# Narrow reciprocal roots as GpSimd powers, wide ones on VectorE in two pieces, side stages respaced, layer 1's scores in pairs

**Profiler page.** How to read it: one execution, slowest core, us unless ns; L and a number is a source line. 1 busy time by engine, 2 the same in 40 slices (tenths; PEclk the granted TensorE clock), 3 DMA queues, 4 the chain that set the end, 5 groups by cost and what they waited for, 6 DMA issues and landing times.

```text
span 1178.1 us, 16413 instructions
## 1 busy us (share of the span) xinstructions
PE 945.5 (80%) x6192; PEld 570.6 (48%) x6192; DVE 602.3 (51%) x1483; ACT 499.6 (42%) x1008; POOL 314.5 (27%) x538
## 2 busy tenths in 40 slices
PE   2845768878798888988799888988888888988857
PEld 1625535534545455554556455554555453544434
DVE  2544565565753566465663566455653574245021
ACT  1314215245445444444445445454445343524524
POOL 4203104213412232133412232133412220311311
PEclk9576657676789776986788776986789767857959
DMA  4000000000000000000000000000000000000000
GB/s 138 1 9 1 1 9 2 1 1 10 1 1 1 19 1 1 2 10 10 1 1 2 19 1 1 1 11 1 1 1 2 10 1 0 11 1 1 10 1 10
DMA packets 13726, 9.05 MB, mean 8 GB/s; under 512 B 2128, under 2 KB 13136, under 8 KB 13648
## 3 DMA queue, kind: packets, MB, share of 16 engines
q1 hardware_dynamic: 13648, 8.00, 2.3%
HBM read 5.64 MB, written 2.10 MB: 7 GB/s over the span
## 4 chain that ended last, share of the span: by engine, by line
PE 64%; DVE 25%; ACT 5%; issue 4%; POOL 1%; DMA 0%; SPq 0%; POOLq 0%; ACTq 0%; DVEq 0%
PE side L456 13%; PE side L343 9%; PE outs L394 7%; DVE mneg L852 7%; PE side L444 6%; PE scores L374 6%; PE maxima L356 5%; PE side L492 4%; PE side L414 4%; PE maxima L359 4%; PE outs L432 3%; PE side L439 3%; ACT p L637 2%; DVE hB L993 2%; DVE p L862 2%
## 5 line engine op out<-in xcount | busy, mean ns | idle before, releaser
L852 DVE TENSOR_REDUCE mneg<-maxima 128x2 f32<-128x256 f32 (+3 forms) x256 | 211.2, 825 | 321.3 <-PE maxima L359 319.6
L637 ACT ACTIVATE p<-scores 128x1024 f32<-128x1024 f32 (+3 forms) x256 | 180.1, 704 | 188.7 <-PE scores L374 187.5
L1079 POOL TENSOR_SCALAR_AFFINE_SELECT p<-p 128x256 f32<-128x256 f32 x256 | 106.9, 417 | 526.9 <-ACT p L637 526.8
L356 PE MATMUL maxima<-ks,qs 24*128 24x384 f32 (+3 forms) x512 | 110.8, 429 | 102.0 <-DVE mneg L852 101.7
L374 PE MATMUL scores<-qs,ks 25*128 25x256 f32 (+3 forms) x512 | 129.0, 501 | 20.5 <-ACT p L637 18.2
L356 PEld LDWEIGHTS maxima<-ks,qs 24*128 24x128 f32 x512 | 61.5, 237 | 131.5 <-DVE mneg L852 128.5
L394 PE MATMUL outs<-p,v2x 128*32 128x512 f32 (+3 forms) x1024 | 115.2, 587 | 1.0 <-POOL p L1079 1.0
L374 PEld LDWEIGHTS scores<-qs,ks 25*128 25x128 f32 x512 | 57.1, 219 | 100.0 <-issue 60.6
L359 PE MATMUL maxima<-negb,idb 128*128 128x128 bf16 x512 | 85.2, 258 | 0.0
L1087 POOL TENSOR_SCALAR_AFFINE_SELECT p<-p 128x512 f32<-128x512 f32 x64 | 41.0, 641 | 165.3 <-ACT p L646 165.3
L414 PE MATMUL side<-qs,ks 24*128 24x128 f32 x512 | 58.9, 334 | 23.7 <-DVE p L862 20.6
(11 more groups left out here) (169 smaller groups left out, 1528.0 us busy)
## 6 DMA issues: line engine op xcount, KB each, us to landing
x_in<-x_dram SPq DMA_DIRECT2D x8, 256.0 KB, 2.9
qs<-mT SPq DMA_DIRECT2D x128, 2.0 KB
out_dram<-yout SPq DMA_DIRECT2D x8, 256.0 KB, 2.3
sb_t_cos<-t_cos_dram SPq DMA_DIRECT2D x1, 512.0 KB, 4.8
sb_t_sin<-t_sin_dram SPq DMA_DIRECT2D x1, 512.0 KB, 5.0
sb_w_l<-w_l_dram SPq DMA_DIRECT2D x2, 256.0 KB
sb_w_qkv<-w_qkv_dram SPq DMA_DIRECT2D x2, 192.0 KB, 3.6
sb_w_u<-w_u_dram SPq DMA_DIRECT2D x3, 128.0 KB
```

The costliest lines, as they stand in the source:

```text
L356: nc.tensor.matmul(mb[:, i, 0:n + 128], qs[rows, b % 2, g, n:n + 128], ks[rows, b % 2, g, 0:n + 128], start=True, stop=False, skip_group_c ...
L637: A_(p2[kt][:, 2 * hp:2 * hp + 2, :], eb[:, :, 0:n], ACT.Exp, scale=float(D) ** -0.5).then_inc(exp_done, 1)
L852: V.tensor_reduce(mneg[:, g, 2 * hp:2 * hp + 2, qt], mb[:, :, 0:128 * (qt + 1)], AX.X, ALU.max, negate=True)\
L1079: Q.affine_select(out=diag, in_=diag, compare_op=ALU.is_ge, fill=0.0, base=0, pattern=[[0, 2], [1, 128]], channel_multiplier=-1).then_inc( ...
```

**Starting point.**

- median of 3 runs: 1180.33 us (1179.66 to 1181.99)
- the profiled execution: 1180.29 us, span 1178.1 us
- PE busy: 945.5 us (80%), 6192 matmuls
- DVE busy: 602.3 us (51%), 1483 instructions
- ACT busy: 499.6 us (42%)
- POOL busy: 314.5 us (27%)
- mean granted TensorE clock: 0.764
- chain that ended last: PE 64%, DVE 25%, ACT 5%, issue 4%, POOL 1%

**Computes.**

```python
x = x + attn(layernorm(x))          # layer 1
x = x + ffn(layernorm(x))           # layer 2

def attn(x):                        # retention: no softmax
    q, k = rope(x @ Wq.T), rope(x @ Wk.T)
    out = ((q @ k.T) / sqrt(8) * decay) @ v            # decay is 0 above the diagonal
    out = (out - mean) * rsqrt(var + 1e-5)             # over the 8 channels of a head
    return (out * gn_weight + gn_bias) @ Wo.T

def ffn(x):
    h = rms(x, n1_w)                                   # x * rsqrt(mean(x*x) + eps) * w
    q, k = rms(heads(h @ wq.T)), rms(heads(h @ wk.T))  # over the 8 channels of a head
    ao = softmax(causal(q @ k.T / sqrt(8))) @ v @ wo.T
    x = x + ao                                         # channels 0 to 31 of ao set to 0
    xf = rms(x, n2_w)
    wts = top2(softmax(xf @ gate_w.T))
    moe = sum(wts[e] * expert_e(xf) for e in range(4)) # MLPs with gelu or silu, 256 hidden
    return x + moe                                     # channels 0 to 31 of moe set to 0
```

**Patch.**

`rsqrt` is gone. The three narrow roots (lead, pre, tail) are one GpSimd `pow` with exponent -0.5 each: VectorE computes the variance, signals `var_ready`, and waits for `root_ready` where the root is used, one step (lead: two places) later. The two wide roots stay on VectorE in two pieces on two neighbouring steps, seed with one Newton round, then two rounds. Most side stages get a later step, with a step more between some producers and consumers, and the order of `before`, `lead` and `tail` within a step changes; ScalarE's exponential of the gate moves to the start of the next iteration. `retained_scores` writes two score tiles at a time, its matmuls in turn from two groups of 32 rows. The steps of TensorE, ScalarE and GpSimd that are not shown move as `SIDE_UNITS` and VectorE's do; GpSimd calls `root` for pre at step 9, for tail at step 26 and for lead at place 4.

```diff
     NF + 0: [(-2, "DN0")],
     NF + 1: [(1, "N1"), (-1, "MT3")],
-    NF + 2: [(-2, "DN1"), (2, "XN")],
-    NF + 4: [(-2, "DN2")],
-    NF + 5: [(1, "ON")],
-    NF + 6: [(1, "WO1"), (-2, "DN3")],
+    NF + 2: [(-2, "DN1")],
+    NF + 4: [(2, "XN"), (-2, "DN2")],
+    NF + 6: [(-2, "DN3"), (1, "ON")],
+    NF + 7: [(1, "WO1")],
     NF + 9: [(0, "MT0")],
-    NF + 10: [(1, "H")],
-    NF + 11: [(1, "Q20"), (1, "Q21")],
-    NF + 12: [(1, "Q22"), (1, "Q23")],
+    NF + 12: [(1, "H")],
+    NF + 13: [(1, "Q20"), (1, "Q21")],
+    NF + 14: [(1, "Q22"), (1, "Q23")],
     NF + 17: [(0, "MT1")],
-    NF + 18: [(2, "Q10"), (2, "Q11")],
-    NF + 19: [(1, f"S21{g}") for g in range(G)] + [(2, "Q12"), (2, "Q13")],
-    NF + 20: [(1, f"S20{g}") for g in range(G)] + [(-1, "N20"), (-1, "N21")],
-    NF + 22: [(-1, "AO")],
-    NF + 23: [(-1, "WO2"), (2, "QT")],
-    NF + 24: [(2, "ST")],
+    NF + 20: [(-1, "N20"), (-1, "N21"), (2, "Q10"), (2, "Q11")],
+    NF + 21: [(2, "Q12"), (2, "Q13")],
+    NF + 22: [(1, f"S21{g}") for g in range(G)] + [(-1, "AO")],
+    NF + 23: [(1, f"S20{g}") for g in range(G)],
+    NF + 24: [(-1, "WO2")],
     NF + 25: [(0, "MT2")],
-    NF + 26: [(2, f"S10{g}") for g in range(G)],
-    NF + 27: [(-1, "XF")],
-    NF + 28: [(2, f"S11{g}") for g in range(G)] + [(-1, "GATE")],
+    NF + 26: [(2, "QT")],
+    NF + 27: [(2, "ST")],
+    NF + 28: [(2, f"S10{g}") for g in range(G)],
+    NF + 29: [(-1, "XF")],
+    NF + 30: [(2, f"S11{g}") for g in range(G)] + [(-1, "GATE")],
...
                 at = slice(128 * t, 128 * t + 128)
-                for j in range(J):
-                    dst = side(f"SC{t}{j}", b)
-                    rows = slice(SW * j, SW * j + SHIFT)
+                for pair in ((0, 1), (2, 3)):
+                    dst = [side(f"SC{t}{j}", b) for j in pair]
                     for g in range(G):
-                        last = nc.tensor.matmul(dst[:, 128 * g:128 * g + 128], ks1[rows, g, at], qs1[rows, g, at],
-                                                start=True, stop=True)
-                    last.then_inc(side_filled, 1)
+                        for j in pair:
+                            rows = slice(SW * j, SW * j + SHIFT)
+                            last = nc.tensor.matmul(dst[j % 2][:, 128 * g:128 * g + 128], ks1[rows, g, at], qs1[rows, g, at],
+                                                    start=True, stop=True)
+                            if g == G - 1:
+                                last.then_inc(side_filled, 1)
...
-                    if s in (0, 2, 4) and on(it - 2):
+                    if s in (0, 2) and on(it - 2):
                         down(it - 2, s // 2)
-                    if s == 19 and on(it + 1):
-                        before(it + 1, s)
-                    if on(it + 2):
+                    if s == 4 and on(it + 2):
                         lead(it + 2, s)
-                    if s != 19 and on(it + 1):
-                        before(it + 1, s)
+                    if s == 4 and on(it - 2):
+                        down(it - 2, 2)
                     if s == 6 and on(it - 2):
                         down(it - 2, 3)
+                    if on(it + 1):
+                        before(it + 1, s)
                     if s in MT_AT and on(it + MT_AT[s][0]):
                         maxima_transposed(it + MT_AT[s][0], MT_AT[s][1])
+                    if s in (28, 30) and on(it + 2):
+                        lead(it + 2, s)
                     if on(it - 1):
                         tail(it - 1, s)
+                    if s not in (4, 28, 30) and on(it + 2):
+                        lead(it + 2, s)
...
-            def rsqrt(name):
+            def halving(name):
 
                 v, i, y, t = (a[:] for a in scratch[name])
                 step(V.tensor_scalar(i, v.bitcast(i32), 1, None, ALU.logical_shift_right))
                 step(V.tensor_scalar(y.bitcast(i32), i, -1, RSQRT_SEED, ALU.mult, ALU.add))
-                for _ in range(3):
-                    step(V.tensor_tensor(t, y, y, ALU.mult))
-                    step(V.scalar_tensor_tensor(t, t, -0.5, v, ALU.mult, ALU.mult))
-                    step(V.scalar_tensor_tensor(y, t, 1.5, y, ALU.add, ALU.mult))
+                newton(name)
+
+            def newton(name):
+
+                v, i, y, t = (a[:] for a in scratch[name])
+                step(V.tensor_tensor(t, y, y, ALU.mult))
+                step(V.scalar_tensor_tensor(t, t, -0.5, v, ALU.mult, ALU.mult))
+                step(V.scalar_tensor_tensor(y, t, 1.5, y, ALU.add, ALU.mult))
...
                 if s == 3:
-                    rsqrt("norm1")
+                    halving("norm1")
                 if s == 4:
+                    newton("norm1")
+                    newton("norm1")
+                if s == 5:
                     V.tensor_tensor(nat[:].rearrange("p t (h d) -> p (t h) d", d=D), o1[:].rearrange("p t (h d) -> p (t h) d", d=D),
                                     bc(ry[:], D), ALU.mult).then_inc(nat_ready, 1)
-                if s == 7:
+                if s == 8:
                     if b >= 3:
                         dve.wait_ge(base_ready, count(base_ready, b - 3, 1))
                     src = side("WO1", b)
                     V.tensor_tensor(x1[:, b % 3], x_in[:, b % 2], pieces(src[:]), ALU.add).then_inc(x1_ready, 1)
                     dve.wait_ge(x1_ready, count(x1_ready, b, 1))
                     moments(x1[:, b % 3], 1)
-                rv, _, ry, _ = scratch["pre"]
-                if s == 8:
+                rv, ry = scratch["pre"]
+                if s == 9:
                     step(V.tensor_scalar(rv[:, 0:NT], mv[:, 1, :, 1], EPS_LN, None, ALU.add))
 
 
-                    step(V.scalar_tensor_tensor(rv[:, NT:2 * NT], rv[:, 0:NT], EPS_RMS, mv[:, 1, :, 1], ALU.mult, ALU.add))
-                    rsqrt("pre")
-                if s == 9:
+                    V.scalar_tensor_tensor(rv[:, NT:2 * NT], rv[:, 0:NT], EPS_RMS, mv[:, 1, :, 1], ALU.mult, ALU.add)\
+                        .then_inc(var_ready["pre"], 1)
+                if s == 10:
+                    dve.wait_ge(root_ready["pre"], count(root_ready["pre"], b, 1))
                     for t in range(NT):
                         i = V.tensor_scalar(nat[:, t, :], x1[:, b % 3, t, :], mv[:, 1, t, 0:1], ry[:, NT + t:NT + t + 1],
                                             ALU.subtract, ALU.mult)
                     i.then_inc(nat_ready, 1)
+                if s == 11:
                     for t in range(NT):
                         i = V.tensor_scalar(z[:, b % 3, t, :], x1[:, b % 3, t, :], mv[:, 1, t, 0:1], ry[:, t:t + 1],
                                             ALU.subtract, ALU.mult)
                     i.then_inc(z_ready, 1)
                 rv, _, ry, _ = scratch["norm2"]
-                if s == 14:
+                if s == 16:
                     for m in range(2):
                         dve.wait_ge(sq2_ready, count(sq2_ready, b, m + 1))
                         i = V.tensor_reduce(red2[:, 64 * m:64 * m + 64],
@@ -951,20 +976,23 @@
                                             AX.X, ALU.add)
                     step(i)
                     step(V.tensor_scalar(rv[:], red2[:], 1.0 / D, EPS_RMS, ALU.mult, ALU.add))
-                if s == 15:
-                    rsqrt("norm2")
-                if s == 16:
+                if s == 17:
+                    halving("norm2")
+                if s == 18:
+                    newton("norm2")
+                    newton("norm2")
+                if s == 19:
                     for n in (1, 0):
                         V.tensor_tensor(qk[:, n].rearrange("p t (h d) -> p t h d", d=D),
                                         raw[:, :, n * C:n * C + C].rearrange("p t (h d) -> p t h d", d=D),
                                         bc(ry[:].rearrange("p (t s h) -> p t s h", t=NT, s=2)[:, :, n, :], D), ALU.mult)\
                             .then_inc((q2_normed, k2_normed)[n], 1)
-                if s == 18:
+                if s == 20:
                     dve.wait_ge(high2_ready, count(high2_ready, b, 1))
                     V.tensor_tensor(stack_k[:, :, :, D:2 * D].bitcast(f32r), qk[:, 1].rearrange("p t (h d) -> p t h d", d=D),
                                     stack_k[:, :, :, 0:D], ALU.subtract).then_inc(low2_k, 1)
-                if s in (19, 20):
-                    n = 20 - s
+                if s in (22, 23):
+                    n = 23 - s
                     if b >= 2 and n:
                         dve.wait_ge(e_filled, count(e_filled, b - 2, G * GK))
                     for g in (1, 3):
...
-                rv, _, ry, _ = scratch["lead"]
+                rv, ry = scratch["lead"]
                 if s == 3 - NF:
                     dve.wait_ge(x_loaded, count(x_loaded, b, 16))
                     moments(x_in[:, b % 2], 0)
                 if s == 4 - NF:
-                    step(V.tensor_scalar(rv[:], mv[:, 0, :, 1], EPS_LN, None, ALU.add))
```

(107 more changed lines are left out.)

22 lines of the change are left out of this document (11 added, 11 removed).

**Estimate beforehand.** TensorE waiting for VectorE's reductions of the maxima was taken as the bound. Per sequence 4 + 2 + 1 less 2 us gives 5 us, in 8 sequences 40 us: 1180.3 to 1140 us, range 1112 to 1172.

**Effect.** The edit saved 4.7% of the run time.

The changed kernel takes 1124.83 us, the median of four runs (1119.67 to 1130.84), against 1179.99 us before. The ratio is 0.9532, with a 95% interval of 0.9478 to 0.9586: 55 us less. The profiled execution is one of 1127.52 us.

A forecast was written before the change was run, and what follows sets the result against it.

The forecast's parts named there:

- The main cause: Between reductions of the maxima in a sequence's 32 steps: roots on VectorE hold TensorE up, 102 us idle before that reduction.
- Narrow roots: Residual norm's and tail's roots in the steps: moving them to GpSimd frees 6.1 us of chain, 4 us gained per sequence.
- The lead's root: Third narrow root, among the experts, where TensorE does not wait for VectorE: moving it gains nothing.
- Wide roots in two pieces: VectorE's two wide roots, a reduction now in between: perhaps 1 us of each 3.5 us wait overlaps, 2 us together.
- The strongest way to the other side: GpSimd serves in order behind a mask, VectorE stands still longer at narrow roots: 2 us lost per sequence, 1196 us; slower: 0.09.
- The spacing: Side stages spread over steps: removes some TensorE waits for transposes' inputs, 1 us per sequence together with the paired scores.
- waits elsewhere: Other engines' waits and the later start of layer 1's scores give back 2 us per sequence.
- The pairs: Layer 1's paired scores: save some of their 58.9 us, 1 us per sequence together with the spacing.

**Why the prediction was right, and which of its terms were not.**

**The main cause was named and is shown.** The forecast was 1140 us with a range of 1112 to 1172, on the ground that the reciprocal roots which VectorE computed between two reductions of the maxima held TensorE up. The kernel came out at 1124.8 us. The kernel before with only the roots changed took 1140.1 us, 40 us less than before; the changed kernel with all roots put back took 1172.8 us, 48 us more than with the new ones. So the roots are the main cause: 40 us by themselves, 48 us within the change, of 55. With them alone, four sequences in the middle of the run took 501.2 instead of 532.3 us, and 22.9 us of that is idle time of TensorE, 5.7 us a sequence; the forecast had 6 us for narrow and wide roots together. The idle time of TensorE that ended with a reduction of the maxima fell from 101.7 to 75.2 us with the roots alone. That it is 38.0 us in the changed kernel is not the roots' doing alone: with the old roots, the new spacing by itself brought it to 60.7 us. The roots alone also took the very 1140 us that were forecast for the whole change; that is a coincidence, since the forecast for the roots was 48 us.

**Narrow roots, 4 us a sequence: right in size, less so in the way.** They were said to free 6.1 us of chain a sequence and to win 4 us of it. Put back on VectorE in the changed kernel they cost 36.4 us (1161.2 against 1124.8), 4.5 us in each of 8 sequences. The lead's root, which was to bring nothing, was put back with them and not measured by itself; in the sequence looked at in the trace before, VectorE stood idle for 3.7 us after it. The forecast saw the gain as waits. In four middle sequences they cost 28.9 us, of which only 5.8 us is idle time of TensorE and 23.1 us the same matmuls taking longer at a lower granted clock (0.79 to 0.83 instead of 0.84 to 0.86). That the size came out is in part luck. The unknown in it, how long GpSimd takes, measured 1.65 us for 8 numbers a partition and 1.02 us for 4. A step lay between request and use, and most of that time was hidden: VectorE waited seven times for the residual norm's root, 4.4 us in all, and 1.1 us for the tail's.

**Wide roots in two pieces, 2 us together: roughly right.** Measured 11.6 us in all (the changed kernel with every root as before took 1172.8 us, with the wide ones split 1161.2), 1.5 us a sequence. In four middle sequences 8.0 of the 8.7 us are idle time of TensorE, as the forecast had it.

**The strongest way to the other side did not happen.** It had VectorE stand still for the roots longer than it had computed them, for 1196 us. VectorE waited 6.7 us in the whole run for the three powers, where the two narrow roots in the steps alone had taken it 6.1 us a sequence; GpSimd waited 60.0 us for VectorE's variances.

**The spacing was mis-sized.** The forecast gave 1 us a sequence to spacing and pairs together and took 2 us back for waits elsewhere. With the new roots, the new places and order of the side stages alone take the kernel from 1140.1 to 1110.2 us: 30 us, some 3.7 a sequence; in four middle sequences, 12.5 us of it is idle time of TensorE and 13.6 us busy time. With the old roots the same spacing brought 3 us (1177.1 against 1179.9 us). It took more idle time off four sequences there, 19.1 us, but the same matmuls took 467.1 instead of 454.9 us, at a granted clock of 0.77 to 0.78 in the last three of the four, and that ate most of it. The gap between 3 and 30 us, then, is in the matmuls' own time, which the forecast did not count. With the old roots and the pairs the spacing brought 27 us (1199.7 to 1172.8).

**The pairs had the wrong sign.** They were to save some of TensorE's time in layer 1's scores. They did: 61.1 us of busy time without them, 52.0 us with them. The Trainium skill says, in TensorE: Matmul & The Clock Gate, section Part 3: Packing small matmuls — row/col tiling, that matmuls on different row groups of the array overlap. The trace agrees, and it shows the overlap without pairs as well: 12 matmuls of three row tiles (groups of 32 rows of the array) took 0.68 us, four of a single one 0.66 us, both at a granted clock of 1.00. What pairs spare is the row tile that ran alone. And the stage was paced by the three side tiles. A pair takes two, and TensorE's idle time ahead of these matmuls rose from 22.7 to 39.0 us. The changed kernel without pairs takes 1110.2 us, so they cost 14.7 us; in the kernel before they cost 19.8 us (1199.7 us). With the old roots and the new spacing, however, the kernel with pairs is the faster one by 4 us (1172.8 against 1177.1). Pairs raised TensorE's idle time in all three; in that one the matmuls' own time fell by more.

**What the sum left out is the clock.** It counted waits only, 5 us a sequence. A sequence became 12.3 us shorter, of which 5.8 us is idle time of TensorE and 6.5 us the same 776 matmuls done sooner: 113.7 us of busy time before, 107.2 after, with the granted clock at 0.78 to 0.81 and then 0.84 to 0.86. In the one sequence taken apart, it rose from 0.90 to 1.00 in the first eight steps and from 0.64 to 0.82 in the next eight. At the end of the program it went the other way: the last sequence and its drain took 11.5 us more, since 749 matmuls were busy for 150.3 instead of 138.2 us at 0.70 to 0.72 instead of 0.74 to 0.78. That the total, 55 us, lies as near to the 40 us foreseen as it does is in part luck: gains by clock and spacing that the sum did not have were partly paid back in the pairs, the start-up (4.5 us) and the end.

**Still open.** Which waits in the places ahead of the next sequence make the clock fall to its lower level, 1.2 GHz, in one schedule and not in another is not settled; the traces show where it fell, not one cause for it. In the changed kernel the same eight expert matmuls, behind the same wait of 0.87 to 0.88 us, took 5.40 us in two of four sequences and 3.70 us in the other two. Of the 18.1 us by which the traces with and without pairs differ, 7.9 us lie in four middle sequences (12.3 us more idle time, 4.3 us less busy time), and 7.1 us in the start-up (139.3 against 132.2 us); the start-up was not taken apart further.

**What to carry to other kernels.**

If an engine both serves a short handshake (here the reduction of the maxima, 32 times a sequence) and does long chains of small dependent instructions, move or cut the chains: each piece between two handshakes can become a wait of the other engine, even if the engine that serves is busy for only half the time (51% here). Before filling several buffers at a time to make matmuls overlap, count the buffers, and look in the trace whether the matmuls do not overlap already: two of three taken at once end the double buffering, and in two of the three kernels tried that cost more than it gave. Test the parts of a change one at a time and together, as they need not add: without pairs the spacing was worth 3 us with the old roots and 30 us with the new ones, pairs cost 15 to 20 us in two kernels and gained 4 us in a third, and the best kernel was the change without one of its three parts. Split each difference into idle and busy time of the limiting engine before naming its cause: here most of what did not add was busy time.

**What the runs showed of the hardware that was not expected.**

- On GpSimd, a power of 8 numbers a partition takes 1.65 us and of 4 numbers 1.02 us, each a single instruction, where VectorE's 11 instructions took 2.4 us of the chain for 8 numbers and 3.7 us for 4 (one of the 11 for 4 numbers took 1.21 us, most others 0.16 to 0.17).
- Of the 49.3 us won in four sequences, 26.2 us is matmul time at a higher granted clock; yet with the new spacing alone the same matmuls took 12.3 us longer although TensorE was idle less. Less idle time does not by itself mean a higher clock.
- The length of the waits just ahead does not tell the clock either: behind two paired groups with 0.87 or 0.88 us of idle time between them, the same eight matmuls took 5.40 us twice, with a granted clock of 0.50 in the stretch looked at, and 3.70 us twice, in one and the same execution.
- Score matmuls of three groups of 32 rows, issued one group after the other, ran side by side: 12 took 0.68 us, where four of a single group took 0.66 us, both at a granted clock of 1.00.
